# Order of one pair's work in a fused five-layer graph kernel: V products ahead of K, row transposition at the opening, weight blocks placed elsewhere

## The edit

Six edits. (1) In the first attention TensorE does the V products of the next pair right after the scores of graph 1, K after them; the semaphores that free the shared banks follow. (2) VectorE evicts V, then K, and copies the transposed probabilities after K. (3) Rows of pair i + 2 are transposed as VectorE's first work of a pair, and split early on ScalarE and GpSimd. (4) VectorE's work on the next phase's weights goes to the end of a pair in the first attention, and into the middle of the scores in the second, one pair later; a next phase that is attention gets a block every second pair. (5) The number of unrolled pairs follows from the next phase (12 for a convolution, 24 for an attention, 2 at the end). (6) VectorE waits for the first phase's bias vector only before its first V eviction.

```diff
@@ -257,7 +257,12 @@
             for i in range(PAIRS - tail, PAIRS):
                 step(i, i % 2)
 
-        PREPARING = 12
+        def preparing(p):
+
+            if p == len(PHASES):
+                return 2
+            blocks = C * len(PHASES[p]["weights"])
+            return 2 * blocks if PHASES[p]["kind"] == "attention" else blocks + 3
 
         def blocks_before(p):
 
@@ -279,7 +284,7 @@
                 return ()
             if PHASES[p]["kind"] == "gcn":
                 return (i - 2,) if 2 <= i <= C * len(PHASES[p]["weights"]) + 1 else ()
-            return {1: (0, 1)}.get(i, (i,) if 2 <= i < C * len(PHASES[p]["weights"]) else ())
+            return (i // 2,) if i % 2 and i < 2 * C * len(PHASES[p]["weights"]) else ()
 
         def closed_by(ph, i):
 
@@ -429,9 +434,9 @@
                         if m != 0:
                             last.then_inc(in_psum, 1)
 
-                def opening_v(J, s, g):
+                def opening_v(J, s, g, frees):
                     xT = {"hi": xT_hi[s], "lo": xT_lo[s]}
-                    hold(pe, k_ready, 2 * J + 1 + g)
+                    hold(pe, frees, 2 * J + 1 + g)
                     steps = [(a, b, c) for c in range(C) for a, b in (("hi", "hi"), ("hi", "lo"), ("lo", "hi"))]
                     for n, (a, b, c) in enumerate(steps):
                         last = nc.tensor.matmul(PROJ_BANKS[g][:, 0:D], xT[a][:, c, g * N:(g + 1) * N],
@@ -521,7 +526,12 @@
                     P0 = PAIRS * ph["p"]
                     if start and before:
                         pe.wait_ge(dT_ready, 2 * PAIRS * (before["k"] + 1))
+                    v_first = ph["masked"] and main
                     q_free = [[(v_ready, 2 * J - 1)], [(v_ready, 2 * J)]]
+                    k_free = [[(q_ready, 2 * J + 1)], [(q_ready, 2 * J + 2)]]
+                    if v_first:
+                        q_free = [[(v_ready, 2 * J - 1), (k_ready, 2 * J - 1)], [(v_ready, 2 * J), (k_ready, 2 * J)]]
+                        k_free = [[(v_ready, 2 * J + 1)], [(v_ready, 2 * J + 2)]]
                     ahead = opening and main and ph["masked"]
                     whole, none, some = (0, 3 * C), (0, 0), 6
                     if ahead:
@@ -548,18 +558,21 @@
                         opening_qk(o, 0, q_in_psum, q_free, start)
                     if main:
                         scores(I, s, 1)
+                    if v_first and opening:
+                        opening_v(J, o, 0, q_ready)
+                        opening_v(J, o, 1, q_ready)
                     if start:
                         await_weight(1)
                     if opening:
-                        opening_qk(o, 1, k_in_psum, [[(q_ready, 2 * J + 1)], [(q_ready, 2 * J + 2)]])
+                        opening_qk(o, 1, k_in_psum, k_free)
                     if start:
                         await_weight(2)
                     if ph["masked"]:
                         if main:
                             transpose_prob(I, 0, range(R))
-                        if opening:
-                            opening_v(J, o, 0)
-                            opening_v(J, o, 1)
+                        if opening and not main:
+                            opening_v(J, o, 0, k_ready)
+                            opening_v(J, o, 1, k_ready)
                         if main:
                             weigh_values(I, R0, s, 0, is_first(i))
                             transpose_prob(I, 1, range(R))
@@ -793,6 +806,8 @@
                     if not main and p == 0:
                         split_weights(0, range(C * len(ph["weights"])))
                         act.wait_ge(bq_ready, 1)
+                    if main and opening and ph["masked"]:
+                        rows_high(*rows_of(ph, i + 2), s)
                     if main:
                         exps(I, 0, (0,))
                     if ph["masked"]:
@@ -829,8 +844,6 @@
                     if main:
                         exps(I, 1, (2,))
                         copy_probT(I, 0)
-                        if opening and ph["masked"]:
-                            rows_high(*rows_of(ph, i + 2), s)
                         exps(I, 1, (3,))
                         split_weights(p + 1, split_here(p + 1, i))
                         copy_att(I, 0)
@@ -904,7 +917,7 @@
                     if main:
                         square_context(ph, i, 0)
 
-                run_pairs(act, step, PREPARING)
+                run_pairs(act, step, preparing(p + 1))
                 if p + 1 == len(PHASES):
                     square_context(ph, PAIRS - 1, 1)
                     close_convolution(ph)
@@ -938,11 +951,12 @@
                     else:
                         nc.vector.tensor_tensor(lo, w_raw[:, n, c, :], hi, ALU.subtract).then_inc(w_lo_ready, 1)
 
-            def prepare(p, i):
-
-                split_weights(p, split_here(p, i))
+            def prepare(p, i, behind=0):
+
+                if isinstance(i, int):
+                    split_weights(p, split_here(p, i - behind))
                 mean_weights(p, centred_here(p, i))
-                if isinstance(i, int) and i == PREPARING - 1:
+                if isinstance(i, int) and i == preparing(p) - 1:
                     centre_vectors(p)
 
             def centre_vectors(p):
@@ -1131,9 +1145,13 @@
                             opening_k(J, o, 0)
                             opening_k(J, o, 1)
                         transpose_rows(ph, 1, 1)
+                        if ph["masked"]:
+                            dve.wait_ge(vec_loaded, 16 * len(ph["vectors"]))
                         opening_v(J, o, 0)
                         opening_v(J, o, 1)
                     elif ph["masked"]:
+                        if opening:
+                            transpose_rows(*rows_of(ph, i + 2), s)
                         for r in range(R):
                             take_scores(I, s, 0, r)
                         if closing:
@@ -1142,26 +1160,24 @@
                         for r in range(R):
                             take_scores(I, s, 1, r)
                         if opening:
-                            opening_k(J, o, 0)
-                            opening_k(J, o, 1)
-                            transpose_rows(*rows_of(ph, i + 2), s)
-                        copy_probT_rest(I)
+                            opening_v(J, o, 0)
+                            opening_v(J, o, 1)
                         if closing:
                             row_stats(ph, i - 1, 1)
                             row_mean(ph, i - 1, 1)
-                        if opening:
-                            opening_v(J, o, 0)
                         rcp_of_all(I, 0)
                         if opening:
                             opening_mask(i + 1, J, o)
-                            opening_v(J, o, 1)
+                            opening_k(J, o, 0)
+                            opening_k(J, o, 1)
+                        copy_probT_rest(I)
                         rcp_of_all(I, 1)
-                        prepare(p + 1, i)
                         if closing:
                             normalise(ph, i - 1, 1)
                         residual(i, I, s, 0)
                         row_stats(ph, i, 0)
                         row_mean(ph, i, 0)
+                        prepare(p + 1, i)
                     else:
                         if closing:
                             att_low(I - 1, 1)
@@ -1173,6 +1189,7 @@
                         take_scores(I, s, 0, 3)
                         gate_rows(i, I, 0)
                         softmax_rcp(i, I, 0, 0)
+                        prepare(p + 1, i, 1)
                         take_scores(I, s, 1, 0)
                         take_scores(I, s, 1, 1)
                         softmax_rcp(i, I, 0, 1)
@@ -1397,7 +1413,7 @@
                         rows_low(*rows_of(ph, i + 1), o)
                         sum_context(ph, i, 0)
 
-                run_pairs(dve, step, PREPARING)
+                run_pairs(dve, step, preparing(p + 1))
                 if p + 1 == len(PHASES) or PHASES[p + 1]["kind"] == "attention":
                     sum_context(ph, PAIRS - 1, 1)
                 if p + 1 == len(PHASES):
@@ -1407,7 +1423,8 @@
             V = 0
             for ph in PHASES:
                 V += len(ph["vectors"])
-                dve.wait_ge(vec_loaded, 16 * V)
+                if ph["p"] > 0:
+                    dve.wait_ge(vec_loaded, 16 * V)
                 if ph["kind"] == "attention":
                     attention(ph)
                 else:
@@ -1467,9 +1484,11 @@
                             scale_prob(i, I, 0)
                             add_bo(i, s)
                             scale_prob(i, I, 1)
+                        if ph["masked"] and not is_last(i):
+                            rows_low(*rows_of(ph, i + 2), s)
                         if not is_first(i):
                             make_rstd(ph, i - 1, 1)
-                    if not is_last(i):
```

(1 more changed line is left out.)

## What the kernel has to compute

```python
def attention_masked(x, adj):          # block 0: 12 heads of 32
    q, k, v = heads(x @ Wq + bq), heads(x @ Wk + bk), heads(x @ Wv + bv)
    s = q @ k.T / sqrt(32) + beta * adj
    s = where(adj > 0, s, -9e15)
    return merge(softmax(s) @ v)

def convolution(h, adj):               # block 1: two layers; block 3: one
    a = softmax(h @ h.T / sqrt(384)) * adj
    a = a / (sum(a, -1) + 1e-10)
    ctx = upper(a) @ (h @ Wl.T + bl) + diag(a) * (h @ Ws.T + bs) + lower(a) @ (h @ Wr.T + br)
    return relu(normalise(ctx) * g + beta)

def attention_biased(x, adj):          # block 2
    q, k, v = heads(x @ Wq.T), heads(x @ Wk.T), heads(x @ Wv.T + bv)
    p = softmax(q @ k.T / sqrt(384) + 2 * adj)
    return merge(p @ v) @ Wo.T + bo
```

## The kernel as it stood

| what | us |
|---|---|
| measured time, median of 3 (2519.29 to 2520.74) | 2519.91 |
| profiled execution: its own time | 2519.45 |
| profiled execution: span | 2517.7 |
| TensorE busy (PE), of the span | 2447.2 |
| VectorE busy (DVE) | 2287.2 |
| ScalarE busy (ACT) | 1659.4 |
| TensorE busy between 25 and 300 us (first attention) | 270.31 |
| TensorE busy between 300 and 575 us | 267.49 |
| TensorE busy between 1500 and 2010 us (second attention) | 490.84 |
| first w_hi of the launch starts on ScalarE at | 7.93 |
| one transposition of a pair's rows on VectorE (L975) | 0.97 |
| VectorE idle before it takes graph 0's scores, in the pair after 301 us | 0.47 |
| one V eviction on VectorE (L1031) | 0.56 |

### One profiled run, no edit

How to read it: one execution, slowest core, us unless ns; L and a number is a source line. 1 busy time by engine, 2 the same in 40 slices (tenths; PEclk the granted TensorE clock), 3 DMA queues, 4 the chain that set the end, 5 groups by cost and what they waited for, 6 DMA issues and landing times. The chain is left out here.

```text
span 2517.7 us, 72016 instructions
## 1 busy us (share of the span) xinstructions
PE 2447.2 (97%) x20544; PEld 2296.3 (91%) x20544; DVE 2287.2 (91%) x8795; ACT 1659.4 (66%) x5713; POOL 814.6 (32%) x1516
## 2 busy tenths in 40 slices
PE   7999999999999999999999999999999989999998
PEld 7988999989999999999999988889999989999998
DVE  6998888889998888999999889998888889999998
ACT  5888888884444444555555577777777774555555
POOL 1112112211111111344333355545545552333433
PEclk9999999999999999999999999999999999999999
DMA  5332333324323332544344432222232224344332
GB/s 141 73 84 72 75 84 84 75 72 110 73 65 67 73 69 60 144 98 102 95 96 104 115 88 63 63 63 63 66 75 69 63 58 99 93 98 104 95 94 81
DMA packets 636298, 211.71 MB, mean 84 GB/s; under 512 B 513008, under 2 KB 636144, under 8 KB 636144
## 3 DMA queue, kind: packets, MB, share of 16 engines
q1 hardware_dynamic: 636144, 210.19, 34.6%
HBM read 147.20 MB, written 62.91 MB: 83 GB/s over the span
## 5 line engine op out<-in xcount | busy, mean ns | idle before, releaser
L766 ACT ACTIVATE prob<-score,neg_max 128x128 f32<-128x128 f32 x1536 | 596.0, 394 | 118.3 <-DVE neg_max L1048 118.3
L618 PE MATMUL bank<-w_hi,xT_hi 128*128 128x384 f32 x1728 | 598.0, 346 | 0.0
L618 PE MATMUL bank<-w_hi,xT_lo 128*128 128x384 f32 x1728 | 581.6, 337 | 0.0
L618 PE MATMUL bank<-w_lo,xT_hi 128*128 128x384 f32 x1728 | 581.4, 336 | 0.0
L416 PE MATMUL bank<-xT_hi,w_hi 128*128 128x256 f32 x1152 | 336.5, 292 | 16.2 <-DVE w_lo L939 13.8
L618 PEld LDWEIGHTS bank<-w_lo,xT_hi 128*128 128x128 f32 x1728 | 325.2, 188 | 0.0
L618 PEld LDWEIGHTS bank<-w_hi,xT_hi 128*128 128x128 f32 x1728 | 324.8, 188 | 0.0
L618 PEld LDWEIGHTS bank<-w_hi,xT_lo 128*128 128x128 f32 x1728 | 324.3, 188 | 0.0
L416 PE MATMUL bank<-xT_hi,w_lo 128*128 128x256 f32 x1152 | 324.2, 281 | 0.0
L416 PE MATMUL bank<-xT_lo,w_hi 128*128 128x256 f32 x1152 | 324.1, 281 | 0.0
L766 ACT ACTIVATION_READ_ACCUMULATOR prob<-score,neg_max 128x1 f32 x1536 | 295.4, 192 | 0.0
(11 more groups left out here) (125 smaller groups left out, 6354.6 us busy)
## 6 DMA issues: line engine op xcount, KB each, us to landing
between<-y_out SPq DMA_DIRECT2D x256, 192.0 KB, 1.9
x_in<-between SPq DMA_DIRECT2D x512, 96.0 KB, 3.0
x_res<-between SPq DMA_DIRECT2D x96, 384.0 KB, 3.4
adj_in<-in_adj SPq DMA_DIRECT2D x160, 128.0 KB, 3.1
x_in<-in_x SPq DMA_DIRECT2D x128, 96.0 KB, 3.3
x_res<-in_x SPq DMA_DIRECT2D x32, 384.0 KB, 3.4
out_dram<-y_out SPq DMA_DIRECT2D x64, 192.0 KB, 1.9
w_raw<-in_L_gnn_Wk SPq DMA_DIRECT2D x2, 576.0 KB, 6.0
```

The source lines that it names most:

```text
L618: last = nc.tensor.matmul(dst, xT[a][:, c, g * N:(g + 1) * N], w[b][:, weight, c, :], start=x == 0, stop=x == len(steps) - 1)
L766: last = nc.scalar.activation(prob[g][:, r, m, :], score[g][:, r, m, :], ACT.Exp, bias=neg_max[g][:, hd:hd + 1], scale=-1.0, accum_out=p_s ...
```

## Measured

The kernel now needs 1.9% more time.

| | us |
|---|---|
| kernel before, median of 5 runs beside the new one (2519.29 to 2521.43) | 2520.74 |
| kernel after, median of 5 runs (2567.32 to 2571.22) | 2568.23 |
| ratio as recorded (the two medians give 1.0188) | 1.0194, 95% interval 1.018 to 1.0208 |
| profiled execution after: its own time | 2570.41 |
| its span | 2568.3 |

What follows compares the result with a forecast made beforehand. TensorE was taken to set the time in the first attention. Pairs 43 plus weight pairs 8, minus start 4 and second attention 8, gave +39 us, shaded to +36: 2556 us, range 2527 to 2580.

Steps and rivals of the forecast that it cites:

- TensorE was called full: First attention: TensorE busy 270.31 of 275 us sets the time, so reordering saves little and uncovered waits cost in full, 31 pairs.
- The wait before the weighing: First attention, each pair: nothing stands between probability transposes and weighing to hide VectorE's copies; a wait of 0.8 us.
- The wait of K for V's eviction: First attention, each pair: K needs VectorE's V eviction, ending near 308.5 against V products near 308.1; 0.4 to 0.5 us.
- The transposition of rows at the opening of a pair: First attention: transposition (0.97 us) enters a gap of 0.47 before the scores are taken; 0.4 us more a pair.
- overlap: First attention, each pair: 0.2 to 0.3 us allowed off the added waits, leaving 1.4 us times 31 pairs, 43 us.
- The weight work: First attention: weight work now stands just before the transposition in eleven pairs; 8 us more in all.
- The start: Kernel start: TensorE waits 13.75 us for w_lo, which no longer waits for the vector; about 4 us go.
- The second attention: Second attention: TensorE waits 16.6 us for attT_lo in 17 places; weight work moved to an earlier VectorE wait gives back 8.
- The convolutions: Convolutions: almost no TensorE wait there, so spreading weight blocks gives about nothing.
- The way to the other side: First attention: VectorE runs early enough to close both new waits; only start and second attention count, about 2508 us; faster 0.13.
- shaded to 36: Whole kernel: the summed growth of 39 us was lowered to 36, giving 2556 us.

## Looking back

### Why the prediction was right

The kernel took 2568.23 us against 2520.74 before; forecast were 2556 us, a range of 2527 to 2580, and slower with a chance of 0.83. Direction and main mechanism held. Of the growth of 47.5 us 36 were forecast, and several sizes were off.

**The main cause: V products moved away from behind the transposes.** In the first attention TensorE sets the time; it works through its list in order and waited for almost nothing (4.4 us in the 275 us from 25 to 300). Before, the list ran K products, transposes of graph 0's probabilities, V products, weighing of values. The weighing needs the transposes copied back by VectorE, and the V products of 3.3 us covered that copy of 1.0 us. With V ahead of K the weighing stands right behind the transposes, and TensorE waits 0.83 to 0.86 us in nearly each pair. Shown from both sides: the kernel before with V ahead of K alone took 2559.1 us; the kernel after with K put back ahead of V took 2525.6 us. And with V still ahead of K, but transposes put between V and K and the copies ahead of K's eviction, it took 2524.9 us, with no wait left before K or the weighing. So the cause is the lost cover and not the order of V and K itself.

The Trainium skill says in "Perfetto Trace Analysis", section "Matmuls", that independent groups of matmuls should rotate through PSUM banks so that the evacuation of one overlaps the matmuls of the next. The traces agree, and show how much hangs on which group stands next: 1.23 us from transposes to the next product with V products there, 2.30 us with the dependent weighing there.

**Point by point.**

- TensorE was called full, so that any uncovered wait costs in full: right. The pair read row by row grew by 1.71 us, and the longer distances on TensorE and the late scores account for 1.71.
- The wait before the weighing was put at 0.8 us: 0.83 measured. What the pair lost there is 1.07 us, since the V products could start on the heels of the transposes while the weighing needs their last result out and copied: 1.23 us from the start of the transposes to the next product, now 2.30.
- The wait of K for V's eviction was put at 0.4 to 0.5 us: 0.35 lost, 0.21 of it shown as a wait. The late scores have a small share in it; with V ahead of K alone, and the rows transposed in their old place, it was 0.26.
- The transposition of rows at the opening of a pair was put at 0.4 us a pair: 0.29 in the pair of the whole change, 0.20 alone (pairs of 16.93 us against 16.73, 2525.3 us in all).
- From these, 0.2 to 0.3 us were taken off for overlap, to 1.4 us a pair. This step failed: pairs without weight work grew by 1.65 us. That the three terms unshaded add up to just that (0.8 + 0.45 + 0.4) is in part luck: the first was 0.27 us too small, the other two 0.1 us too large each.
- The weight work (VectorE's work on the weights of the next phase) at the end of a pair was put at 8 us in all, on top of what every pair loses. The twelve pairs that it touches grew by 10 us more than twelve others, some 2 of them in two stretches at a lower granted clock (0.92 and 0.81). So the size was near, but it hides how much hangs on the place. With the work put back to its old place in the first attention alone, the first convolution began 14.2 us earlier, and the kernel took 2555.0 us. Its 1.2 us a pair stand just ahead of the transposition and the scores, where VectorE is already late, so nearly all of it is passed on. In the old place it had cost 0.5 us a pair in the kernel before (17.2 us against 16.73), and it costs nothing there once pairs are 18.4 us long, since it lies in a wait of VectorE.
- The start was to give back 4 us by no longer waiting for the bias vector. TensorE started at 10.70 us where it had started at 13.75, 3.05 us earlier, and 2.55 of them reached the first scores. The estimate left out that VectorE and GpSimd would now work at the same time (below). No run had this edit alone; in the trace of the kernel before with V ahead of K, VectorE's first w_lo is shown behind that vector's transfer:

```profile
12.75 1.50 DVE L947 TENSOR_TENSOR w_lo<-w_raw,w_hi 128x384 fp32r<-128x384 f32 x3 [5.19 <-DMA vec<-in_L_gnn_bv]
```

- The second attention was to give back 8 us: it gave 8.9. TensorE's waits for VectorE's low part of the attention output (attT_lo) fell from 20.2 to 9.7 us, and pairs with weight work from 20.52 to 19.60 us, the length of all its others. That it is the new place is read from the traces; no run had it alone.
- The convolutions were to give nothing: -0.2 us in the two, +0.5 in the last.
- The way to the other side was that VectorE, rid of the transposition in its middle, would run early enough to close the new waits. It did not: the scores of graph 1 hold it until V's products are all but done, with or without the transposition there, and at the copy VectorE itself had waited 0.50 us for the transposes, so an earlier VectorE would not have closed that wait.

The sum, 39 us before it was shaded to 36 without a reason given, missed the 50.6 us between the two profiled spans by 11.6. The pairs of the first attention grew by 61.2 us against a forecast 51: 8 of the 10 us are the overlap taken off, 2 are the weight pairs (as much as the two stretches at a lower clock cost). The start adds 1.4 (less came back), the end of the first attention 0.6, the last convolution 0.5; the second attention takes off 0.9, the two convolutions 0.2.

### What to carry to other kernels

When an engine that sets the time works through an in-order list, look at what each pair of neighbours in the list covers: before moving a long independent block, ask which copy or eviction runs under it, and what will stand behind the producer once it is gone. The same extra work of an assisting engine was free in front of something that the engine waits for anyway (here TensorE's transposes of the attention output), and cost nearly its full length in front of something that waits for it (here the scores). A reorder whose main fault is lost cover can be mended by moving the producer too: the transposes between V and K gave back 43 us, to 2524.9 us, which is still no faster than the kernel before.

### What the runs showed of the hardware

VectorE's subtractions for w_lo at the start took 0.55 us each in the kernel before (nine, 0.549 to 0.557). In the kernel after the first took 1.93 us. It began while GpSimd was in its subtraction for xT_lo, and ended 0.42 us behind it; the other eight took about 0.55. Timeline after, VectorE and GpSimd:

```profile
8.62 1.93 DVE L952 TENSOR_TENSOR w_lo<-w_raw,w_hi 128x384 fp32r<-128x384 f32 x1 [1.32 <-ACT w_hi L700]
...
8.33 1.80 POOL L1442 TENSOR_TENSOR xT_lo<-hT,xT_hi 128x768 fp32r<-128x768 f32 x1 [5.96 <-ACT xT_hi L712]
...
10.70 0.55 PE L421 MATMUL bank<-xT_hi,w_hi 128*128 128x256 f32 x1 [10.70 <-DVE w_lo L952]
```

So the quicker start of VectorE ran into GpSimd, and 1.4 us of it went there; TensorE starts 0.15 us after this w_lo. It is the same in the three other runs with the early start, whose first w_lo began at 8.36, 8.81 and 9.13 us, each time 0.3 us after GpSimd's subtraction, and took 1.93 us. The Trainium skill has the mechanism in "SBUF — State Buffer", section "SBUF: two separate sides": an instruction of VectorE with two SBUF inputs and one of GpSimd that reads SBUF take a shared port as an exclusive lock, and the later one is blocked until the other ends. The numbers here agree: both have two SBUF inputs, and the later one ends about its own length (0.42 against 0.55 us) behind the other's end.
